# Attention in two batches of 16 blocks of keys instead of three of 11, 11 and 10

**Profiler page.** The page is one execution under the profiler, slowest core; times in us unless marked ns, Lnnn a source line. Parts: engine busy times, 40 slices in busy tenths (PEclk is TensorE's granted clock), DMA queues, the critical chain, the costliest instruction groups (busy, mean ns, idle before and its releaser), DMA issues. The chain is left out here.

```text
span 2731.1 us, 45910 instructions
## 1 busy us (share of the span) xinstructions
PE 2609.5 (96%) x16420; PEld 1700.5 (62%) x16420; DVE 1849.3 (68%) x2602; ACT 1309.4 (48%) x2402; POOL 1916.6 (70%) x1085
## 2 busy tenths in 40 slices
PE   4999779999999999999999999999999999999597
PEld 3888636666666666666666666666666666665385
DVE  6333296777777777777777777777777777771367
ACT  2444215555555555555555555555555555555213
POOL 1111318888888788888887888888788888888404
PEclk9999859999999999999999999999999999999799
DMA  5444545555556755555577555556675555555543
GB/s 213 156 155 155 152 136 109 110 104 114 111 113 134 183 109 115 110 113 117 117 145 177 113 115 112 114 110 126 151 172 110 114 112 111 114 105 105 169 141 123
DMA packets 178931, 352.40 MB, mean 129 GB/s; under 512 B 47650, under 2 KB 64608, under 8 KB 177696
## 3 DMA queue, kind: packets, MB, share of 16 engines
q0 software_dynamic: 55296, 201.35, 37.5%
q1 hardware_dynamic: 123424, 148.31, 16.4%
HBM read 89.03 MB, written 59.11 MB: 54 GB/s over the span
## 5 line engine op out<-in xcount | busy, mean ns | idle before, releaser
L895 POOL TENSOR_TENSOR p_den_pool<-p_den_pool,p_probs 128x1024 f32<-128x1024 f32 x576 | 1479.3, 2568 | 32.5
L752 ACT ACTIVATE p_probs<-p_scores 128x512 f32<-128x512 f32 x2048 | 1104.3, 598 | 512.4 <-PE p_scores L676 461.3
L791 DVE SCALAR_TENSOR_TENSOR p_run_max<-p_ring,p_aa_col,p_run_max 128x512 f32<-128x512 f32 x1736 | 1157.4, 742 | 272.5 <-PE p_ring L622 190.7
L676 PE MATMUL p_scores<-p_q_hl,p_k_hl 64*128 64x512 f32 x6144 | 1157.6, 394 | 3.8 <-DVE p_run_max L791 2.2
L676 PEld LDWEIGHTS p_scores<-p_q_hl,p_k_hl 64*128 64x128 f32 x6144 | 845.0, 185 | 143.9 <-issue 61.0
L684 PE MATMUL p_out<-p_probs,p_v 128*64 128x512 f32 x4096 | 900.1, 594 | 0.0
L676 PE MATMUL p_scores<-p_q_ext,p_k_ext 64*128 64x512 f32 x2048 | 697.5, 389 | 0.0
L622 PE MATMUL p_ring<-p_q_max,p_k_max 64*128 64x512 f32 x1798 | 687.0, 408 | 0.4 <-DVE p_run_max L790 0.4
L684 PEld LDWEIGHTS p_out<-p_probs,p_v 128*64 128x64 f32 x4096 | 285.6, 137 | 559.8 <-issue 531.3
L904 POOL DMA_DIRECT2D p_den_dma<-p_probs x352 | 309.4, 879 | 236.8 <-ACT p_probs L752 128.4
L676 PEld LDWEIGHTS p_scores<-p_q_ext,p_k_ext 64*128 64x128 f32 x2048 | 367.7, 185 | 19.8
(11 more groups left out here) (116 smaller groups left out, 1829.5 us busy)
## 6 DMA issues: line engine op xcount, KB each, us to landing
p_den_dma<-p_probs POOLq DMA_DIRECT2D x384, 512.0 KB, 4.6
q_scratch<-p_qk_st SPq DMA_DIRECT2D x32, 512.0 KB, 2.8
k_scratch<-p_qk_st SPq DMA_DIRECT2D x32, 512.0 KB, 2.8
p_q_hl<-q_scratch SPq DMA_DIRECT2D x32, 512.0 KB, 4.6
p_k_hl<-k_scratch SPq DMA_DIRECT2D x32, 512.0 KB
p_x<-x_in SPq DMA_DIRECT2D x8, 1024.0 KB, 12.3
v_scratch<-p_v_and_sq SPq DMA_DIRECT2D x32, 256.0 KB, 2.3
p_q_max<-q_scratch SPq DMA_DIRECT2D x32, 256.0 KB, 3.3
```

What stands on the lines that cost most here:

```text
L676: last = nc.tensor.matmul(scores[:, jt % 2, h, :], weight, moving, start=(term == 0), stop=(term == 3))
L752: nc.scalar.activation(probs[:, jt % PSLOTS, h, :], scores[:, jt % 2, h, :], ACT.Exp, scale=0.25).then_inc(probs_ready, 1)
L791: return nc.vector.scalar_tensor_tensor(out=run_max[:, h, :], in0=scored, scalar=own, in1=run_max[:, h, :], op0=ALU.add, op1=ALU.max)
L895: nc.gpsimd.tensor_tensor(den_pool[:, slot, :, :], before, probs[:, jt % PSLOTS, :, :], ALU.add).then_inc(pool_added, 1)
```

**Old kernel.**

| | before |
|---|---|
| median of 3 runs | 2742.3 us (2741.05 to 2743.35) |
| profiled execution, its own time | 2732.91 us |
| its span | 2731.1 us |
| granted TensorE clock, mean | 0.978 |
| TensorE matmul busy | 2609.5 us (96%) |
| VectorE busy | 1849.3 us (68%) |
| ScalarE busy | 1309.4 us (48%) |
| GpSimd busy | 1916.6 us (70%) |

**Reference program.**

```python
q = to_tokens(_conv1x1(fmap, wq, gain_in))
k = to_tokens(_conv1x1(fmap, wk, gain_in))
v = to_tokens(_conv1x1(fmap, wv, gain_in))
AA = jnp.sum(q * q, axis=-1)
qk = jnp.einsum('bid,bjd->bij', q, k)
sim = -(AA[:, :, None] + AA[:, None, :] - 2.0 * qk) * scale
attn = jax.nn.softmax(sim, axis=-1)
out = jnp.einsum('bij,bjd->bid', attn, v)
...
x = x + _L0_conv_ref(_gn(x), L0_conv_wq, L0_conv_wk, L0_conv_wv, L0_conv_wo)
x = x + _L1_conv_ref(_gn(x), L1_conv_inhibition_filter)
```

**Change tried.** The batches of a tile become two of 16 blocks. The slots of the maxima are given for 16 blocks (80 slots on each head): 15 entries each, and the 16th comes in the last slot. The denominators of the tile before are summed on TensorE after the first batch, of two, where they were after the second, of three. The blocks of maxima that are computed two tiles ahead, in the last batch and ahead of the first tile, are 16, where they were 10.

```diff
-BATCHES = ((0, 11), (11, 11), (22, 10))
+BATCHES = ((0, 16), (16, 16))
 LAST = len(BATCHES) - 1
-DEN_BATCH = 1
-
-
-MAX_SLOTS = {11: ((4, 9, 14, 19, 25, 31, 37, 43, 48, 52), (0, 5, 10, 15, 21, 27, 33, 39, 45, 50)),
-             10: ((4, 9, 14, 19, 25, 31, 37, 42, 47), (0, 5, 10, 15, 21, 27, 33, 39, 44))}
+DEN_BATCH = 0
+
+
+MAX_SLOTS = {16: ((4, 9, 14, 18, 23, 29, 35, 40, 46, 52, 57, 63, 69, 75, 78),
+                  (0, 5, 10, 15, 20, 26, 31, 37, 43, 49, 55, 60, 66, 72, 77))}
```

**Outcome.** Change in run time: +0.48%.

The kernel with two batches takes 2753.09 us (median of 12 runs, 2747.3 to 2760.42), the kernel before 2739.84 us (median of 12, 2731.16 to 2748.0). The ratio is 1.0048, 95% interval 1.0034 to 1.0062: slower by about 13 us. The profiled executions span 2746.7 us and 2731.1 us, 15.6 us apart.

What follows compares the result with a forecast made beforehand. TensorE was taken to set attention's pace, stalling on VectorE's maxima in batches of 16. From 2742 us, +31 in the tiles, +8 at the start and -2 at the end gave 2779 us, range 2757 to 2797.

Steps and rivals of the forecast that it cites:

- the ring and VectorE: In attention's scoring, VectorE's maxima (1.33 us a block against TensorE's 1.15) lag until the three banks make TensorE wait.
- +1.0 us a tile: In attention's tiles, two new stalls less one seam and two old stalls; times 31 tiles with maxima, +31 us.
- the stall of 0.9 us in each batch of 16: At slot 78, TensorE arrives at 17.8 us but VectorE's 27th read ends at 18.7 us; 1.8 us a tile.
- the two old ones: Two stalls of 0.2 us a tile in the kernel before, counted as saved.
- The seam: -0.5 us a tile: Between scoring and products with V, about 0.5 us a batch of seam and small stalls; one fewer a tile.
- The start: +8 us: Ahead of the first tile, maxima grow from 10 blocks to 16, paced by VectorE alone; 12 more cost 8 us.
- The end: -2 us: At the end of attention, leaving out the maxima taken ahead saves about 2 us.
- The other side: The ring's waits stay hidden, 31 seams of 0.6 us go, less 6 at the ends: about 2730 us; faster 0.07.

**Why the prediction was wrong.**

Forecast was 2779 us, in a range of 2757 to 2797; measured were 2753.09 us, 13 us more than before and not 37. The direction was right, and so was the mechanism that carried most of the sum; the size of its term was not, and the term for the end had the right sign for a wrong reason, which is luck. In what follows a tile is 2 heads with 512 queries (there are 32), a slot is the place of one matmul on each head, and a seam is the change from scoring a batch to its products with V and back.

- **Main cause, the ring and VectorE.** The forecast said that with 16 blocks in a row VectorE, which folds the products for the maxima out of a ring of three PSUM banks, falls so far behind that TensorE waits for a bank in every batch. It does: with VectorE's operations halved in width, scoring of 16 blocks fell from 19.32 to 18.89 us and from 20.39 to 20.00, 0.82 us a tile, while the kernel with batches of 11, 11 and 10 gained only 0.16. VectorE therefore costs two batches 0.66 us a tile more, about 19 us over 29 tiles, and this is the largest part of what the change costs; one seam less gives 0.18 us a tile, about 5 us, back. These prices are medians over 28 tiles of one execution each. The whole kernels with narrowed maxima are still 15.9 us apart (2743.3 and 2727.4 us), as the one with two batches waited 17.6 us at the changes of the pair of heads, so no total shows the gain.
- **The step that failed: +1.0 us a tile, and in it the stall of 0.9 us in each batch of 16.** The tile takes 0.48 us more (67.15 to 67.63 us), and from the first score of the first tile to that of tile 30 it is 14.8 us where 31 were forecast. The stall was the difference of two times at slot 78, where the last maximum with a place in the ring stands: VectorE would have the bank free at 18.7 us, and TensorE would be there by itself at 17.8. The first was right: slot 78 starts at 18.73 us. The second was not: with VectorE's operations halved in width TensorE comes there at 18.21 us. So VectorE delays it by 0.52 us there, and by 0.43 and 0.39 in the scoring of the two batches. The forecast took slots of 0.23 us, which is their pace where nothing is waited for (0.227), and counted small waits once a batch, as part of the seam. But waits for ScalarE's exponentials grow with the length of the batch: one of 0.24 us in a batch of 11, and three of 0.22 to 0.25 in a batch of 16. With 0.1 us at the first slots they bring TensorE to slot 78 0.4 us later, which nearly halves the stall. The 18.21 us are measured with VectorE out of the way; that ScalarE is what holds TensorE there is read from the trace, and no run took ScalarE's part away. In the forecast's terms the stall less the two old ones was 1.4 us a tile and is 0.66.
- **The seam: -0.5 us a tile.** It is -0.18, all of it in V (0.22 us), for with VectorE's operations halved in width three batches score for 38.86 us together and two for 38.89. A seam does take about 0.3 us of scoring, an estimate from the slots' starts, but the longer batches' waits take that back. The terms given, with the old stalls at 0.2 us each, 1.8 - 0.5 - 0.4, also make 0.9 and not 1.0, which is 3 us over 31 tiles.
- **The start: +8 us.** That more maxima ahead of the first tile put off its scores by VectorE's time for them held: 7.9 us more from the first maximum to the first score, with VectorE at 28 entries where it had 16. The trace of a run with these maxima left out shows 6.9 us back. Its timed ratio, 1.0044 (1.0028 to 1.0061), can't be told from 1.0048, so the share of the start in the timed 13 us rests on traces.
- **The end: -2 us.** It was for maxima no longer made in the last tiles. The trace has -5.5 us from tile 30's first score to the last sum of denominators, with TensorE's last product at the same 128.8 us in both kernels, so the reason is another: the end of attention does not follow TensorE's last product with V but the summing of probabilities by GpSimd and DMA, which finishes 23.4 to 23.8 us behind the start of the last stretch of V, whether V takes 8.80 us or 13.95. The longer last stretch hides in it. With 8 of GpSimd's additions left out in the last tile the last sum came 1.9 us sooner with three batches and 1.1 us later with two: the chain of transfers, 5.03 us each, holds it nearly as long. That the end follows the summing is read from the traces; how much of the 5.5 us the batches fix, these two runs leave open.
- **The other side**, stalls hidden and 31 seams of 0.6 us saved, would have needed both what VectorE's pace denies and three times what a seam less brings.
- The sum of the trace is +7.9 + 14.8 - 5.5 = +17.2 us, of which 1.2 are longer waits at the changes of heads (4.5 us in place of 3.3). These vary from one execution to the next, 0.6 to 4.7 us among three profiled kernels with the same two batches and full-width maxima in the tiles. The same marks explain the miss against the forecast: 16 us less in the tiles and 3.5 less at the end, with the start as forecast; 2.5 us more lie in the kernel before, forecast from at 2742 us and at 2739.84 us over 12 runs. How the timed 13 us divide over start, tiles and end is not settled to better than a few microseconds.

From one start to the next, where VectorE doesn't wait, a maximum takes 0.658 us at 512 columns and 0.39 to 0.40 us at 256: 29 in 19.19 us, the last of which is in it with its full 0.74, and two in 0.88 us, of which 0.48 are the second. Halving the width therefore takes away 40% and not 50. The Trainium skill, "VectorE: DVE Perf Modes", section "The TRN2 errata", gives a VectorE operation from PSUM as 120 cycles and one per element at 0.96 GHz. By that page it is an estimate of 0.658 us for 512 columns and of 0.392 us for 256, and the trace agrees with both.

In the tiles TensorE's matmuls of maxima had no wait for VectorE over 0.15 us before, 59 after, 14.2 us in all, and none after with the maxima narrowed. The Trainium skill, "Perfetto Trace Analysis", section "Identifying Performance Opportunities", under "Optimization Strategy", says that the same gap repeating on the engine that should be saturated can mean too few buffers. The trace agrees: the gaps repeat in every tile, and the buffers are the three banks.

**What to carry to other kernels.**

Where an engine is slower than the one that feeds it inside a stage and catches up between stages, the length of the stage is limited by the buffers between them: the lag a unit times the number of units must stay below what the buffers hold. A stall forecast as the difference of two times of 18 us takes the error of both: here one was right within 0.1 us, the other 0.4 us early, and the stall came out at about double. So before a remainder is called a seam, ask which part of it grows with the length of the stage, by two lengths of stage or by the waits for a third engine. And ask at the end of a loop which engine ends last; work lengthened on another one can hide there, as 5.15 us of V did here.

**What was not expected of the hardware.**

- With VectorE's maxima halved in width a tile took 0.82 us less, but the span of the one execution fell by 3.4 us and not by 24. 13 us went into waits at changes of the pair of heads, where ScalarE waited for accumulating transfers to free its slots, and 6 us into a later end. The loads of the next heads' K and V fall into the same tiles; that they slow these transfers is not shown. In the kernel after, tile 24 takes 4.6 us more than the median and tile 16 nothing more; one such wait in tile 24:

```profile
2040.16 2.07 ACT L752 ACTIVATE p_probs<-p_scores 128x512 f32<-128x512 f32 x4 [3.16 <-DMA p_den_dma<-p_probs]
```

- Accumulating transfers of 512 KB within SBUF, each waiting for the one before, follow at 5.03 us. The 12 transfers of a tile, 11 of them accumulating, are by that an estimate of 60 us of a period of 67.6, so by this estimate the chain has little slack, although the mean busy share of the DMA engines is 0.57 in both kernels (from 500 to 2400 us).
